# A graph network's node stage: statistics used one step later, and a new order of work on TensorE, ScalarE and VectorE

### What is the reference?

```python
x1  = layernorm(x + x @ W_self + bias_lang)           # first layer, a node without edges
hid = relu(x1 @ uW1[:128] + ub1)                      # second layer's update
upd = hid @ uW2 + ub2 + x1
y   = layernorm(upd) * gamma + beta
out = layernorm(x1 + y)
```

### What does the change do?

The offsets say how many steps after its load a group is worked on; the scaling by the second norm moves from 5 to 6, the shift of the third norm from 6 to 7, the output from 6 to 8, and forming x1 from 2 to 3. The scaled rows go to a new buffer `y_out` instead of back to `w`. VectorE begins a step with the scaling and x1, which use a reciprocal of the step before, then the sum, both statistics, the reciprocal, and the rest. TensorE's order in a step was X, S, U, T (with edge rows, logits), V; it becomes V (of the group before), T (with edge rows, logits), X, S, U. ScalarE's order was square root, copy of X, squares, Relu, copy of T, copy of edge rows, output; it becomes output, square root, copy of T, copy of edge rows, copy of X, squares, Relu.

```diff
-        ADD, SCALE, OUT = 4, 5, 6
+        ADD, SCALE, SHIFT, OUT = 4, 6, 7, 8
...
-        def tail_scale(dve, g, n, slot, B, residual):
+        def tail_scale(dve, g, n, slot, B, residual, rows_out):
...
-                w = B["w"][:, g.slot, j, :]
-                ins = dve.scalar_tensor_tensor(w, w, B["rs"][:, slot, NORM2, j:j + 1], residual[:, j, :],
+                ins = dve.scalar_tensor_tensor(rows_out[:, j, :], B["w"][:, g.slot, j, :], B["rs"][:, slot, NORM2, j:j + 1], residual[:, j, :],
                                                ALU.mult, ALU.add)
...
         def tail_gamma(pool, g, B):
-            need(pool, t_out, g.n - 3)
+            need(pool, t_y, g.n - 3)
...
+            y_out = sb("y_out", [P, 4, QUAD, F], F32, ctx)
...
-                        g = at(turn, k, 3)
+                        g = at(turn, k, ADD)
                         if g.real:
                             pe.wait_ge(c_hid, g.n + 1)
                             need(pe, t_v, g.n)
                             pe.matmul(pV[:, :], ones_b[:, :], along(u2n3), start=True, stop=False)
...
+                        g, (n, slot, _) = at(turn, k, OUT), batch(turn, k, 2)
+                        if g.real:
+                            need(act, s_out[g.slot // 2], 16 * g.turn)
+                            tail_out(act, g, slot, B, y_out[:, g.slot], rows_of(o_out, g))
                         n, slot, real = batch(turn, k, 1)
                         if real:
                             before = at(turn, k, 2)
                             if before.real:
                                 act.wait_ge(b_sq, before.n + 1)
                             batch_root(act, n, slot, B, slice(NORM1, NORM3 + 1))
...
-                        b, a, c, f = at(turn, k, 2), at(turn, k, ADD), at(turn, k, SCALE), at(turn, k, OUT)
+                        b, a, c, f = at(turn, k, 3), at(turn, k, ADD), at(turn, k, SCALE), at(turn, k, SHIFT)
                         n, slot, real = batch(turn, k)
-                        before, old, had = batch(turn, k, 1)
+                        last, last_slot, had = batch(turn, k, 1)
+                        used, used_slot, _ = batch(turn, k, 2)
...
+                        if c.real:
+                            need(dve, t_out, c.n - 3)
+                            tail_scale(dve, c, used, used_slot, B, rows_of(x1, c), y_out[:, c.slot])
+                        if b.real:
+                            dve.wait_ge(b_rs, used + 1)
+                            need(dve, s_x1[b.slot // 2], 16 * b.turn)
+                            need(dve, c_X, b.n - 3)
+                            for j in range(QUAD):
+                                ins = dve.scalar_tensor_tensor(
+                                    rows_of(x1, b)[:, j, :], pS[b.slot % 2][:, j * F:(j + 1) * F],
+                                    B["rs"][:, used_slot, NORM1, j:j + 1], beta_b[:, :], ALU.mult, ALU.add)
+                            ins.then_inc(c_x1, 1)
                         if a.real:
                             tail_add(dve, a, B, pV, c_V, a.n + 1, rows_of(x1, a))
+                        if c.real:
+                            dve.wait_ge(t_y, c.n + 1)
+                            stats(dve, y_out[:, c.slot], B["st"][:, slot, NORM3]).then_inc(b_st[NORM3], 1)
+                        if a.real:
                             dve.wait_ge(t_v, a.n + 1)
                             stats(dve, B["v"][:, a.slot % 2], B["st"][:, slot, NORM2]).then_inc(b_st[NORM2], 1)
-                        if had:
-
-                            need(dve, t_out, before - 6)
-                            batch_inverse(dve, before, old, B, slice(NORM1, NORM3 + 1))
-                            dve.wait_ge(b_rs, before + 1)
...
+                        if had:
+
+                            need(dve, t_out, last - 7)
+                            batch_inverse(dve, last, last_slot, B, slice(NORM1, NORM3 + 1))
+                        if real:
+                            if c.real:
+                                dve.wait_ge(b_st[NORM3], c.n + 1)
+                            if a.real:
+                                dve.wait_ge(b_st[NORM2], a.n + 1)
+                            batch_halves(dve, n, slot, B)
...
+                        if f.real:
+                            tail_shift(dve, f, last, last_slot, B)
                         if real:
...
                             batch_spread(dve, n, slot, B)
                             batch_variance(dve, n, slot, B)
```

More of the change, by code:

```diff
@@ L447, in tail_gamma, with tail_out @@
         def tail_gamma(pool, g, B):
-            need(pool, t_out, g.n - 3)
+            need(pool, t_y, g.n - 3)
             pool.wait_ge(t_v, g.n + 1)
             pool.tensor_tensor(B["w"][:, g.slot], B["v"][:, g.slot % 2], along(gamma_b), ALU.mult).then_inc(t_w, 1)
-        def tail_out(act, g, slot, B, out_rows):
+        def tail_out(act, g, slot, B, rows_in, out_rows):
             act.wait_ge(t_nm, g.n + 1)
             for j in range(QUAD):
-                ins = act.activation(out_rows[:, j, :], B["w"][:, g.slot, j, :], ACT.Identity,
+                ins = act.activation(out_rows[:, j, :], rows_in[:, j, :], ACT.Identity,
                                      bias=B["nm"][:, g.slot % 2, j:j + 1], scale=B["rs"][:, slot, NORM3, j:j + 1])
@@ L640, in step @@
                     def step(turn, k):
-                        g = at(turn, k, 3)
+                        g = at(turn, k, ADD)
                         if g.real:
-                            pe.wait_ge(c_x1, g.n + 1)
-                            need(pe, c_x1t, g.n)
+                            pe.wait_ge(c_hid, g.n + 1)
+                            need(pe, t_v, g.n)
+                            pe.matmul(pV[:, :], ones_b[:, :], along(u2n3), start=True, stop=False)
                             for j in range(QUAD):
[L646 to L662, removed]
+                                ins = pe.matmul(pV[:, j * F:(j + 1) * F], hid_t[:, g.slot % 2, j * P:(j + 1) * P],
+                                                w_u2[:, :], start=False, stop=(j == QUAD - 1))
+                            ins.then_inc(c_V, 1)
                         g = at(turn, k, 0)
@@ L686, in step @@
                         if g.real:
-                            pe.wait_ge(c_hid, g.n + 1)
-                            need(pe, t_v, g.n)
-                            pe.matmul(pV[:, :], ones_b[:, :], along(u2n3), start=True, stop=False)
+                            pe.wait_ge(c_x1, g.n + 1)
+                            need(pe, c_x1t, g.n)
                             for j in range(QUAD):
-                                ins = pe.matmul(pV[:, j * F:(j + 1) * F], hid_t[:, g.slot % 2, j * P:(j + 1) * P],
-                                                w_u2[:, :], start=False, stop=(j == QUAD - 1))
-                            ins.then_inc(c_V, 1)
+                                ins = pe.transpose(pX[:, j * P:(j + 1) * P], rows_of(x1, g)[:, j, :], ident[:, :])
+                            ins.then_inc(c_X, 1)
+                        g = at(turn, k, 1)
+                        if g.real:
+                            pe.wait_ge(c_xt, g.n + 1)
+                            need(pe, c_x1, g.n - 1)
+                            to = pS[g.slot % 2]
+                            pe.matmul(to[:, :], ones_b[:, :], along(lang3c), start=True, stop=False)
+                            for j in range(QUAD):
+                                ins = pe.matmul(to[:, j * F:(j + 1) * F], x_t[:, g.slot % 2, j * P:(j + 1) * P],
+                                                w_self_id[:, :], start=False, stop=(j == QUAD - 1))
+                            ins.then_inc(c_S, 1)
+                        g = at(turn, k, 3)
+                        if g.real:
+                            pe.wait_ge(c_x1t, g.n + 1)
+                            need(pe, c_hid, g.n)
+                            pe.matmul(pU[:, :], w_u1x[:, :], x1_t[:, g.slot % 2, :], start=True, stop=True).then_inc(c_U, 1)
                     steps(pe, step)
@@ L706, in step @@
                             batch_root(act, n, slot, B, slice(NORM1, NORM3 + 1))
+                        g = at(turn, k, 0)
+                        if g.real:
+                            act.wait_ge(c_T, g.n + 1)
+                            need(act, c_S, g.n - 1)
+                            act.copy(x_t[:, g.slot % 2, :], pT[:, :]).then_inc(c_xt, 1)
+                        ends = [(0, SRC)] if isinstance(turn, int) and turn == 0 and k == 0 else []
+                        e, end = turned(turn, k)
+                        if end is not None and has_edges(e):
+                            ends.append((e, end))
+                        for e, end in ends:
+                            act.wait_ge(e_T[end], e + 1)
+                            need(act, e_L, e)
+                            need(act, e_kept[end], 16 * e)
+                            act.copy(e_t[:, end, :], pE[:, :]).then_inc(e_ts[end], 1)
```

(45 more changed lines are left out.)

### What did one profiled run look like?

The page is one execution under the profiler, slowest core; times in us unless marked ns, Lnnn a source line. Parts: engine busy times, 40 slices in busy tenths (PEclk is TensorE's granted clock), DMA queues, the critical chain, the costliest instruction groups (busy, mean ns, idle before and its releaser), DMA issues. The chain is left out here.

```text
span 1544.7 us, 25958 instructions
## 1 busy us (share of the span) xinstructions
PE 1083.5 (70%) x6284; PEld 798.5 (52%) x6284; DVE 1247.6 (81%) x3956; ACT 825.7 (53%) x2229; POOL 886.9 (57%) x930
## 2 busy tenths in 40 slices
PE   0588887888888888311587778777776029999780
PEld 0476676666666766211464555545555016555550
DVE  3399999999999999899689988989988516777671
ACT  0488888788888888511056455555555013433331
POOL 1555555555555564100027777777777755777775
PEclk9999999999999999755599898998887559999995
DMA  2555455545554554310112222222221144444411
GB/s 62 155 186 181 165 186 173 183 170 173 193 177 156 189 177 160 108 28 2 48 48 80 74 67 68 69 87 74 67 68 43 34 116 132 129 126 127 126 45 35
DMA packets 94589, 173.47 MB, mean 112 GB/s; under 512 B 16086, under 2 KB 44539, under 8 KB 94534
## 3 DMA queue, kind: packets, MB, share of 16 engines
q1 hardware_dynamic: 77666, 141.12, 28.0%
q0 software_dynamic: 16256, 31.43, 7.4%
q10 hardware_dynamic: 616, 0.35, 0.1%
HBM read 90.16 MB, written 84.38 MB: 113 GB/s over the span
## 5 line engine op out<-in xcount | busy, mean ns | idle before, releaser
L450 POOL TENSOR_TENSOR n_w<-n_v,gamma_b 128x512 f32<-128x512 f32 x98 | 124.5, 1270 | 214.3 <-DVE n_v L425 214.3
L607 POOL DMA_INDIRECT e_rows<-in_x_dram,e_idx x200 | 197.8, 989 | 46.6 <-issue 36.1
L1241 POOL TENSOR_TENSOR ent<-ent 128x512 f32<-128x512 f32 x100 | 124.4, 1261 | 158.4 <-DVE ent L1138 156.4
L455 ACT ACTIVATE o_out<-n_w,n_nm,n_rs 128x128 f32<-128x128 f32 x392 | 161.4, 482 | 82.2 <-DVE n_nm L431 82.2
L1062 PE MATMUL bank<-w_rel,s_t 128*128 128x512 f32 x200 | 127.8, 749 | 84.2 <-DVE val L1129 74.7
L662 PE MATMUL bank<-x_t,w_u1x 128*128 128x512 f32 x196 | 109.5, 640 | 85.6 <-ACT x_t L711 85.6
L1257 POOL DMA_INDIRECT x_rows<-x_p,put_ix x100 | 114.3, 1143 | 27.8 <-issue 26.9
L1370 POOL DMA_INDIRECT xs_r<-x_rows,get_ix x100 | 102.3, 1023 | 28.3 <-issue 26.3
L1375 POOL DMA_INDIRECT out_dram<-o_e,out_ix x100 | 101.6, 1016 | 29.5 <-issue 27.7
L773 DVE SCALAR_TENSOR_TENSOR x<-bank,n_rs,beta_b 128x128 f32<-128x128 f32 x392 | 110.2, 344 | 10.2 <-DVE n_rs L420 9.1
L1220 DVE TENSOR_TENSOR_SCAN rel_t<-same_g,tails,bank 128x512 f32<-128x512 f32 x96 | 114.9, 1260 | 0.9 <-PE bank L1069 0.9
(11 more groups left out here) (256 smaller groups left out, 3078.5 us busy)
## 6 DMA issues: line engine op xcount, KB each, us to landing
x_in<-in_x_dram SPq DMA_DIRECT2D x49, 512.0 KB
x_rows<-x SPq DMA_DIRECT2D x48, 512.0 KB, 3.0
out_dram<-o_out SPq DMA_DIRECT2D x48, 512.0 KB, 2.8
src_columns<-e_t SPq DMA_DIRECT2D x25, 256.0 KB
dst_columns<-e_t SPq DMA_DIRECT2D x25, 256.0 KB
s_t<-src_columns SPq DMA_DIRECT2D x25, 256.0 KB, 3.4
same_g<-same_run SPq DMA_DIRECT2D x25, 256.0 KB, 3.2
d_t<-dst_columns SPq DMA_DIRECT2D x25, 256.0 KB, 2.8
```

Of the source, the lines that this page charges most:

```text
L450: pool.tensor_tensor(B["w"][:, g.slot], B["v"][:, g.slot % 2], along(gamma_b), ALU.mult).then_inc(t_w, 1)
L455: ins = act.activation(out_rows[:, j, :], B["w"][:, g.slot, j, :], ACT.Identity, bias=B["nm"][:, g.slot % 2, j:j + 1], scale=B["rs"][:, sl ...
L607: pool.indirect_dma_start(e_rows[:, 4 * end + j, :], None, x[:, :], bass.IndirectOffsetOnAxis(ap=e_idx[:, 4 * end + j:4 * end + j + 1], ax ...
L1241: pool.tensor_tensor(dest, en[:, :, a, 0:F], en[:, :, b, 0:F], ALU.add).then_inc(done, 1)
```

### How fast was the old version?

| what | before |
|---|---|
| median of three runs | 1547.01 us (1546.26 to 1552.83) |
| the profiled execution: time, span | 1547.57 us, 1544.7 us |
| busy in the span: PE, DVE, ACT, POOL | 1083.5, 1247.6, 825.7, 886.9 us |
| busy from 100 to 600 us: PE, DVE, ACT, POOL | 415.85, 463.69, 411.51, 283.19 us |
| start of VectorE's sum `n_v` (L425) of one group, and of the group a turn (four groups) later | 320.31 us, 343.96 us |

### What was expected?

The loop through TensorE and ScalarE was to bound the node stage: 23.45 us a turn plus 0.6 for late x1, 24.0. Some 9 us over 24 turns and 5 for the longer pipeline gave 1558 us, range 1527 to 1582.

### What happened to the run time?

The kernel now needs 10.5% more time.

| what | before | after |
|---|---|---|
| median | 1546.74 us | 1709.69 us (1709.14 to 1712.87) |
| ratio after to before, 95% interval | | 1.1048 (1.1017 to 1.1078) |
| the profiled execution: time, span | 1547.57 us, 1544.7 us | 1712.87 us, 1710.8 us |
| busy in the span: PE, DVE, ACT, POOL | 1083.5, 1247.6, 825.7, 886.9 us | 1145.8, 1229.5, 824.2, 887.0 us |
| one turn of four groups (after: from one column store to the next, 298.49 to 329.23 us) | 23.65 us | 30.74 us |

The kernel became 163 us slower, and the forecast was 1558 us. Nearly the whole difference arises in the node stage: 162.6 of the 166.1 us by which the spans of the profiled executions differ. The first transfer of the next stage, which SyncE issues only once the node rows are stored, marks the stage's end; in SyncE's timeline (start, duration, operation) it stands at 652.79 us before,

What follows compares the result with a forecast made beforehand.

Steps and rivals of the forecast that it cites:

- the list of what a turn depends on: Node stage: work of TensorE, ScalarE and VectorE added up to 24.0 us a turn of four groups, with no transfer waits.
- two more steps at the end of the pipeline: Node stage: the pipeline gets two steps longer, at 2 to 3 us each, 5 us more.
- The loop through TensorE and ScalarE: Node stage: V, transposes of x1, S, squares, Relu, next V take 4.74 us a group; with transposes of x, 23.45 a turn.
- VectorE's long step: Node stage: VectorE's step with the logits, about 0.9 us longer, comes one step after TensorE's and makes x1 late.
- The late x1: Node stage: x1 comes late once a turn, adding an estimated 0.6 us, for 24.0 us a turn.
- VectorE's own turn: Node stage: with its dependent operations spread apart, VectorE alone could do a turn in about 22.3 us.
- The strongest way to the other side: Node stage: ScalarE and TensorE overlap better, the loop hides behind VectorE; turn 22.4 us, 1521 us total; chance of faster 0.24.

### Why was the prediction wrong?

**The main cause: the column store.** The change moves the output of a group two steps later. SyncE issues all plain loads and stores of the stage in one program order, and there the store of the last output rows of a turn stands ahead of the store of the edge columns. ScalarE must not overwrite the column buffer before that store has landed. Count in steps, four to a turn: the last group of turn t-2 is group 4t-5; its output came 6 steps later, in step 4t+1, and now comes 8 steps later, in step 4t+3. The copy that needs the column store of turn t stands in step 4t+3. What was a lead of two steps is none. ScalarE then waits for the output store to be issued, for the column store behind it, and for its landing, 5.1 us in each of 22 turns, and through the chain of copy, U (the product with W_u1), Relu and V (the product behind it) all engines wait with it. With nothing but that one output store moved behind the column stores, the changed kernel took 1548.62 us, 161 us less than 1709.69. With nothing but the column stores issued later, the kernel before took 1611.5 us in one run, 62 us more.

The Trainium skill, page "DMA: Bandwidth & Descriptors", section "Anatomy of one DMA — SWDGE (gpsimd) path", says that a wait on a semaphore happens on the issuing engine before dispatch, and not in the DMA engines. The trace agrees, here for SyncE: ScalarE had begun to fill the column buffer at 272.05 us, a turn earlier, and the store of it started only at 298.49, behind the output store of 296.99.

**The clock adds to it.** After the wait of 4.90 us TensorE's U took 2.08 us, in the next steps 1.02; from 304 to 309 us the granted clock was 0.50, which is 1.2 of 2.4 GHz. A turn grew from 23.40 us (output store moved) to 30.74, by 7.34 us: 5.12 are the wait, and the other 2.2 are put down to the lower level. This split is an estimate, not measured apart. It fits the rows: TensorE was busy 4.22 of those 5 us at the half level, and the same work at full level would take about 2.1 us less. Over 22 turns 7.34 us make 161 us, which is the whole loss.

The Trainium skill, page "TensorE: Matmul & The Clock Gate", section "HAM oscillation — how this bites in real kernels", describes a kernel that waits for a transfer in each tile and starts each next one at the low clock. The trace agrees, once a turn, with 0.50 from 304 to 309 us and a U of 1.88 to 2.08 us behind the wait in all 22 turns.

**The step that failed** was the list of what a turn depends on. The forecast of 1558 us added up TensorE, ScalarE and VectorE and took every transfer to stay ahead of its use. The offset of the output was priced only as two more steps at the end of the pipeline, 5 us. Its other effect, on the order in which SyncE's waits come free, was left out and was 161 us. The range, up to 1582 us, had no place for it. That the kernel would be slower was forecast (chance 0.52), but for another reason and by 11 us; that the direction came out is luck.

**The loop through TensorE and ScalarE was right in kind, and a little too long.** The forecast put the new chain of V, transposes, S (the product with W_self), squares, Relu and the next V at 23.45 us a turn, and 0.6 us more for an x1 that comes late once a turn, since VectorE's long step, the one with the logits, comes after TensorE's: 24.0 us. With the late store out of the way a turn takes 23.40 us, and V waits 0.95 us for the Relu in every step. The late x1 is there as well: once a turn the transposes of x1 started 0.87 us behind those of x instead of 0.44, so it cost about 0.43 us. The loop without it is then some 22.97 us (an estimate, 23.40 - 0.43). So 23.40 beside 23.45 is in part luck; the loop was put about 0.5 us too high and the late x1 about 0.2.

**VectorE's own turn was near.** The forecast put it at 22.3 us. With the later statistics, the old orders of TensorE and ScalarE put back, and the column stores and the load of x moved ahead of the output stores, a turn takes 22.43 us at the full clock; 0.90 of them VectorE waits for V, so it is not VectorE's work alone. The later statistics do free VectorE, and the new orders of TensorE and ScalarE (23.39 us with the same transfers) give about 1 us of the 1.2 back. What is left, 0.25 us in each of 24 turns, is 6 us, and the longer pipeline takes nearly all of it: 0.9985 of the time before (0.9969 to 1.0000).

**The strongest way to the other side,** a loop that hides behind VectorE at 1521 us, did not come true for the changed orders. With the old orders of TensorE and ScalarE and those transfers moved, one run of four came near it, at 1522.38 us, with a median of 1541.43. The profiled execution of 1539.46 us had 11 turns of 23.90 instead of 22.43 us, which make 16 of the 17 us between the two: in these turns TensorE's clock fell to the half behind a wait of 1.66 us for the late x1.

### What carries over to other kernels?

When a stage is made deeper, go through the program of the engine that issues the transfers and write beside each wait the step in which it comes free, before and after. A transfer that stands behind a wait for a late result is as late as that result, whatever it carries itself; here it cost 7.34 us a turn, six times what the later statistics gained with the old orders of TensorE and ScalarE (23.65 - 22.43 = 1.22 us). In the profile here the fault showed as all engines becoming less busy at once, and the view of waits had a line in which an engine waits for a DMA.

### What did the runs show of the hardware that was not expected?

TensorE's clock fell to the half after a single wait of about 4.9 us in a turn of 30.7, and it was back at 1.00 in the stretch from 312 us on; a turn paid about 2.2 us for it by the estimate above, nearly half as much as for the wait itself. A shorter wait can go with it too: with the old orders of TensorE and ScalarE put back, and the column stores and the load of x moved ahead of the output stores, TensorE waited 1.7 us for x1 once a turn, and behind that wait the clock fell to the half in 11 turns in a row (mean 0.93 over a turn, 23.90 us) and stayed at 1.00 in the turns before and after them (22.43 us). What decides between the two stays open.

The landing of one and the same store of 256 KB differed between the kernels: 4.1 to 4.6 us in the changed kernel, with a load of 512 KB issued right ahead of it, and 3.0 to 3.5 us in the kernel before with the column stores behind the x1 store, with a store of 512 KB right ahead. That the neighbour makes the difference is not shown.
